# Attention with routed feed-forward on one core: head 0 and 1's first loads issued by ScalarE, and the leading searches moved into the first stage

## The edit

ScalarE issues the loads of heads 0 and 1, spread over the four steps of groups 5 and 6 (6, 6, 3 and 3 issues), behind its other work of each step; the first of them waits for the stores of the first batch element. The end of stage A now searches all five leading tiles of head 1 (EARLY is 21 instead of 18). Behind tile 15 VectorE works out head 0's shift, behind tile 17 TensorE transposes it and VectorE copies it out, and ahead of tile 20 ScalarE issues the three transfers that put it into the stack. Stage B's opening sequence of searches is gone; its slots begin at once.

```diff
-AHEAD = 2
-EARLY = KT + AHEAD
+EARLY = KT + LEAD
...
+def load_stack_part(engine, parts_dram, fold_dram, q_st, k_st, f_st, signal, h, b, first, r):
...
+    qa, ka = PAIRS[r]
+    to = slice(first + r * DH, first + (r + 1) * DH)
+    own = slice(b * L, (b + 1) * L)
+    engine.dma_start(q_st[to, :], rows(parts_dram, qa, 0, own)).then_inc(signal, 16)
+    engine.dma_start(k_st[to, :], rows(parts_dram, ka, 1, own)).then_inc(signal, 16)
+    if first == 0:
+        engine.dma_start(f_st[to, :], rows(fold_dram[:, :, b], ka, 0, slice(0, 2 * QCOLS))).then_inc(signal, 16)
...
+def load_high_folds(engine, fold2_dram, f_st, signal, h, r):
+
+    of = fold2_dram[PAIRS[r][1]].rearrange("(e h d) n -> e h d n", e=2, h=H)[:, h]
+    engine.dma_start(f_st[HALF + r * DH:HALF + (r + 1) * DH, :], of).then_inc(signal, 16)
...
         @block.sync
                 G, g = group(i, s), s // MB % 2
-                if G == GROUPS + 1:
-
-                    for k in range(2):
-                        sp.wait_ge(parts_out[k], 16 * PARTS * GROUPS // 2)
-                        sp.wait_ge(fold_out[k], 16 * PARTS * KD * GROUPS // 2)
-                if G - GROUPS - 1 in (0, 1):
-
-                    n = G - GROUPS - 1
-                    load_stacks(sp, parts_dram, fold_dram, q_st[n], k_st[n], f_st[n], stack_in[n], n, 0)
-                    load_high_folds(sp, fold2_dram, f_st[n], high_in[n], n)
...
         @block.scalar
+            def load_early(i, s):
+
+                n = group(i, s) - GROUPS - 1
+                if n not in (0, 1):
+                    return
+                if s % MB == n == 0:
+                    for k in range(2):
+                        act.wait_ge(parts_out[k], 16 * PARTS * GROUPS // 2)
+                        act.wait_ge(fold_out[k], 16 * PARTS * KD * GROUPS // 2)
+                for first, r in (((0, 0), (0, 1)), ((0, 2), (HALF, 0)), ((HALF, 1),), ((HALF, 2),))[s % MB]:
+                    load_stack_part(act, parts_dram, fold_dram, q_st[n], k_st[n], f_st[n], stack_in[n], n, 0, first, r)
+                    if first:
+                        load_high_folds(act, fold2_dram, f_st[n], high_in[n], n, r)
...
                 if s % MB == 1 and group(i, s) + 1 < GROUPS:
                     scale_tables(group(i, s) + 1)
+                if exists(i, s):
+                    load_early(i, s)
...
+            def load_first_shift():
+
+                act.wait_ge(shift_read, 1)
+                for a in range(SHIFTS):
+                    act.dma_start(q_st[0][HALF + RS + a:HALF + RS + a + 1, :].rearrange("a (t q) -> a t q", q=P),
+                                  shift_rows[a * KT:(a + 1) * KT, :]).then_inc(shift_in, 16)
+
             for qt in range(EARLY):
+                if qt == SHIFT_AT + 2:
+                    load_first_shift()
                 act.wait_ge(pair_mm, 2 * qt + 1)
...
         @block.vector
+                if qt == KT - 1:
+                    dve.wait_ge(near_read, KT)
+                    for step in range(6):
+                        shift_chain(dve, nc, step, 0, chunk_max[0], shift, neg_max, shift_rest, shift_step, None, None)
+                if qt == SHIFT_AT - 1:
+                    dve.wait_ge(shift_mm, 1)
+                    nc.vector.tensor_copy(shift_rows[:], turned_ps[0:SHIFTS * KT, 0:P]).then_inc(shift_read, 1)
...
         @block.tensor
+                if qt == SHIFT_AT - 1:
+                    pe.wait_ge(shift_step, 6)
+
+                    pe.wait_ge(near_read, SHIFT_AT - 1)
+                    nc.tensor.transpose(turned_ps, shift[:], ident_h[:]).then_inc(shift_mm, 1)
...
 stage_b, each engine's opening:
-            for qt in range(EARLY, KT + LEAD):
-                for j in range(QC):
-                    first_bank_free(pe, k)
-                    search(k, qt // KT, qt % KT, j, first_uses[k])
-                    k += 1
-                if qt == EARLY:
-                    first_bank_free(pe, k)
-                    turn_shift(0, k)
-                    k += 1
             bodies(pe, slot_work)
```

More of the change, by code:

```diff
@@ L135, in routed_attention_kernel @@
         counts = keep("counts", [P, (TILES + 1) * T])
+        neg_max = keep("neg_max", [P, KT])
+        shift_rest = keep("shift_rest", [P, 2, KT])
+        shift_rows = keep("shift_rows", [SHIFTS * KT, P], F16)
+        shift_step = top.enter_context(nc.semaphore("shift_step"))
+        shift_read = top.enter_context(nc.semaphore("shift_read"))
+        shift_in = top.enter_context(nc.semaphore("shift_in"))
         stage_a(nc, x, w_qkv, b_qkv, w_out, b_out, sigs_t, wqk_cols, bqk_cols, bv_cols, rope, ident, rank, dispatch, token_id,
                 units, own_head, parts_dram, fold_dram, fold2_dram, xn_dram, v_sb, onehot, ident_sb, ident_h, wout_sb, bout_row, dispatch_sb,
-                id_sb, q_st, k_st, f_st, stack_in, vh, shift, ones, before, chunk_max, exp_scale, counts)
+                id_sb, q_st, k_st, f_st, stack_in, vh, shift, ones, before, chunk_max, exp_scale, counts,
+                neg_max, shift_rest, shift_rows, shift_step, shift_read, shift_in)
         ffn_sb = v_sb
@@ L152, in routed_attention_kernel @@
                 o_moved, rden_done, rden_out, rden_in, normed, rden_dram, onehot, ident_sb, ident_h,
-                dispatch_sb, id_sb, q_st, k_st, f_st, stack_in, vh, shift, ones, before, chunk_max, exp_scale, counts)
+                dispatch_sb, id_sb, q_st, k_st, f_st, stack_in, vh, shift, ones, before, chunk_max, exp_scale, counts,
+                neg_max, shift_rest, shift_rows, shift_step, shift_read, shift_in)
         stage_c(nc, out, o_t, rden_t, o_acc, den, rden, o_moved, rden_done, rden_out, rden_in, normed, rden_dram,
@@ L160, in folded, with rows, load_stacks @@
     return qt % 4 != 0
-def load_stacks(sp, parts_dram, fold_dram, q_st, k_st, f_st, signal, h, b):
-    def rows(dram, a, which, h, cols):
+def load_stack_part(engine, parts_dram, fold_dram, q_st, k_st, f_st, signal, h, b, first, r):
+    def rows(dram, a, which, cols):
         return dram[a, which * D:(which + 1) * D].rearrange("(e h d) n -> e h d n", e=2, h=H)[:, h, :, cols]
-    for first in (0, HALF):
[L169 to L182, removed]
+    qa, ka = PAIRS[r]
[5 more added lines that the diff above has]
+        engine.dma_start(f_st[to, :], rows(fold_dram[:, :, b], ka, 0, slice(0, 2 * QCOLS))).then_inc(signal, 16)
+def load_stacks(engine, parts_dram, fold_dram, q_st, k_st, f_st, signal, h, b):
+    for first in (0, HALF):
+        for r in range(len(PAIRS)):
+            load_stack_part(engine, parts_dram, fold_dram, q_st, k_st, f_st, signal, h, b, first, r)
+def load_high_folds(engine, fold2_dram, f_st, signal, h, r):
+    of = fold2_dram[PAIRS[r][1]].rearrange("(e h d) n -> e h d n", e=2, h=H)[:, h]
+    engine.dma_start(f_st[HALF + r * DH:HALF + (r + 1) * DH, :], of).then_inc(signal, 16)
 def take_rden(dve, nc, slot, u, den, rden, o_moved, rden_done, rden_out):
@@ L193, in take_rden, with shift_chain @@
     nc.vector.reciprocal(rden[a][:], den[a][:]).then_inc(rden_done, 1)
+def shift_chain(dve, nc, step, slot, maxima, shift, neg_max, shift_rest, shift_step, wide_read, last_read):
+    part = [shift[:, a * KT:(a + 1) * KT] for a in range(SHIFTS)]
+    if step == 0:
+        if last_read is not None:
+            dve.wait_ge(wide_read, last_read)
+        ins = nc.vector.tensor_reduce(neg_max[:], maxima[:], AX_X, ALU.max, negate=True)
+    else:
+        dve.wait_ge(shift_step, slot * 6 + step)
+        if step == 1:
+            ins = nc.vector.tensor_scalar(part[0], neg_max[:], 1.0 / SHIFT_UNITS[0], None, ALU.mult)
+        elif step == 2:
+            ins = nc.vector.scalar_tensor_tensor(shift_rest[:, 0, :], part[0], -SHIFT_UNITS[0], neg_max[:],
+                                                 ALU.mult, ALU.add)
+        elif step == 3:
+            ins = nc.vector.tensor_scalar(part[1], shift_rest[:, 0, :], 1.0 / SHIFT_UNITS[1], None, ALU.mult)
+        elif step == 4:
+            ins = nc.vector.scalar_tensor_tensor(shift_rest[:, 1, :], part[1], -SHIFT_UNITS[1], shift_rest[:, 0, :],
+                                                 ALU.mult, ALU.add)
+        else:
+            ins = nc.vector.tensor_scalar(part[2], shift_rest[:, 1, :], 1.0 / SHIFT_UNITS[2], None, ALU.mult)
+    ins.then_inc(shift_step, 1)
 def move_o(sp, slot, o_acc, o_t, o_moved):
@@ L237, in stage_a @@
             units, own_head, parts_dram, fold_dram, fold2_dram, xn_dram, v_sb, onehot, ident_sb, ident_h, wout_sb, bout_row, dispatch_sb,
-            id_sb, q_st, k_st, f_st, stack_in, vh, shift, ones, before, chunk_max, exp_scale, counts):
+            id_sb, q_st, k_st, f_st, stack_in, vh, shift, ones, before, chunk_max, exp_scale, counts,
+                neg_max, shift_rest, shift_rows, shift_step, shift_read, shift_in):
     BODY = 2 * MB
@@ L312, in stage_a @@
         place_ps, bias_ps = pair_ps[0][:, 0:GROUP], pair_ps[0][:, GROUP:2 * GROUP]
+        turned_ps = pair_ps[1][:, 0:GROUP].bitcast(F16)[:, 0:P]
```

(53 more changed lines are left out.)

## The computation

```python
xn = layernorm(x)                                  # x: (2, 2048, 256) float32
q, k, v = heads(xn @ w_qkv + b_qkv)                # 16 heads of 16
q, k = rope(q), rope(k)
o = softmax(q @ k.T / sqrt(16)) @ v
att = o @ w_out + b_out
idx = argmax(xn @ sign(tile_sigs).T)               # one of 8 experts for each token
ffn = (xn @ W[idx]) + b[idx]
out = x + att + ffn
```

## Baseline

| what | value |
|---|---|
| time, median of 3 | 1486.17 us (1485.0 to 1486.28) |
| profiled execution | 1485.69 us, span 1483.9 us |
| mean granted TensorE clock | 0.98 |
| busy: TensorE, VectorE, ScalarE | 93%, 82%, 86% of the span |
| TensorE, VectorE, ScalarE busy, 100 to 110 us | 7.55, 7.94, 6.78 us |
| the same, 110 to 120 us | 8.49, 8.49, 5.81 us |
| the same, 130 to 140 us | 2.50, 1.25, 4.35 us |
| the same, 170 to 180 us | 6.79, 7.12, 3.67 us |
| granted clock 140 to 150, 170 to 180, 190 to 200 us | 0.50, 0.50, 1.00 |
| last projection of stage A ends | 127.1 us |
| head 0's shift chain on VectorE (six instructions) | 165.46 to 167.17 us |
| load of x issued by ScalarE (512 KB) | 0.37 us of issue |

### Its profile

The page is one execution under the profiler, slowest core; times in us unless marked ns, Lnnn a source line. Parts: engine busy times, 40 slices in busy tenths (PEclk is TensorE's granted clock), DMA queues, the critical chain, the costliest instruction groups (busy, mean ns, idle before and its releaser), DMA issues. The chain is left out here.

```text
span 1483.9 us, 33763 instructions
## 1 busy us (share of the span) xinstructions
PE 1378.8 (93%) x13020; PEld 451.8 (30%) x13020; DVE 1224.0 (82%) x2624; ACT 1281.6 (86%) x1631; POOL 341.9 (23%) x421
## 2 busy tenths in 40 slices
PE   5886799999999999999999999999999999998998
PEld 3452122223222232222322322223222222232226
DVE  5887898888888888888888888888888888888803
ACT  5654599999999899999999999999999999997991
POOL 2774135200110031001110211001100310004761
PEclk9997599999999999999999999999999999999999
DMA  5453201211221122112111122112211211113443
GB/s 181 152 175 113 93 28 47 75 47 55 68 62 51 47 64 63 50 47 60 55 56 44 54 68 62 51 47 61 67 49 48 59 55 51 35 39 122 74 64 121
DMA packets 81214, 102.35 MB, mean 69 GB/s; under 512 B 24353, under 2 KB 64689, under 8 KB 80542
## 3 DMA queue, kind: packets, MB, share of 16 engines
q1 hardware_dynamic: 63180, 69.15, 14.1%
q0 software_dynamic: 13296, 27.35, 8.0%
q10 hardware_dynamic: 4578, 3.71, 0.9%
HBM read 69.84 MB, written 25.46 MB: 64 GB/s over the span
## 5 line engine op out<-in xcount | busy, mean ns | idle before, releaser
L1280 ACT ACTIVATE probs<-st_ps 128x1024 f32<-128x1024 f32 x1024 | 1016.0, 1035 | 16.8 <-PE st_ps L1494 6.7
L1307 DVE TENSOR_REDUCE chunk_max<-wide_ps 128x1 f32<-128x512 f32 x1234 | 819.2, 685 | 150.3 <-PE wide_ps L1484 142.0
L1509 PE MATMUL o_ps<-probs,vh 128*32 128x256 f32 x8192 | 656.3, 392 | 18.5 <-ACT o_acc L1266 18.4
L1494 PE MATMUL st_ps<-q_st,k_st 51*128 51x512 f16 x2048 | 633.6, 384 | 0.0
L1484 PE MATMUL wide_ps<-k_st,q_st 48*128 48x512 f16 x1234 | 436.7, 385 | 7.9 <-DVE chunk_max L1307 4.4
L1484 PE MATMUL wide_ps<-f_st,q_st 48*128 48x512 f16 x742 | 285.3, 385 | 16.5 <-DVE chunk_max L1307 11.4
L1246 ACT ACTIVATE apart_abs<-wide_ps 128x512 f32<-128x512 f32 x371 | 225.5, 608 | 82.2 <-PE wide_ps L1484 55.8
L1509 PEld LDWEIGHTS o_ps<-probs,vh 128*32 128x32 f32 x8192 | 161.4, 108 | 367.5 <-issue 316.8
L1313 DVE CUSTOM_DVE_ANT_0 fold_sum<-wide_ps,apart_abs 128x512 bf16<-128x512 f32 x371 | 252.3, 680 | 2.1 <-PE wide_ps L1484 2.0
L1484 PEld LDWEIGHTS wide_ps<-k_st,q_st 48*128 48x128 f16 x1234 | 110.9, 93 | 303.9 <-issue 208.5
L1184 POOL COPY vh<-v_sb 128x256 f32<-128x256 f32 x32 | 12.5, 397 | 766.4 <-ACT o_acc L1266 758.1
(11 more groups left out here) (150 smaller groups left out, 748.0 us busy)
## 6 DMA issues: line engine op xcount, KB each, us to landing
q_st<-qk_parts SPq DMA_DIRECT2D x192, 64.0 KB
k_st<-qk_parts SPq DMA_DIRECT2D x192, 64.0 KB
qk_parts<-parts SPq DMA_DIRECT2D x16, 512.0 KB, 3.4
ffn_sorted<-y_tile SPq DMA_DIRECT2D x40, 128.0 KB, 2.0
xn<-xn_sb SPq DMA_DIRECT2D x8, 512.0 KB, 3.1
o_t<-o_acc SPq DMA_DIRECT2D x128, 32.0 KB
rden_t<-rden SPq DMA_DIRECT2D x32, 128.0 KB, 2.7
v_sb<-in_L_attn_x_dram SPq DMA_DIRECT2D x4, 1024.0 KB, 10.4
```

What stands on the lines that cost most here:

```text
L1280: nc.scalar.activation(probs[kt % P_BUFS][:, half * (L // 2):(half + 1) * (L // 2)], st_ps[half][:], ACT.Exp, scale=scale).then_inc(exp_do ...
L1307: nc.vector.tensor_reduce(maxima[:, qt, j:j + 1], wide_ps[k % WIDE][:], AX_X, ALU.max).then_inc(wide_read, 1)
L1494: mm = nc.tensor.matmul(st_ps[half][:, c * 512:(c + 1) * 512].rearrange("p (c q) -> p c q", c=2), k_st[u][HALF:HALF + RA, kt * P:(kt + 1) ...
L1509: last = nc.tensor.matmul(o_ps[VW * c:VW * (c + 1), half * OQ:(half + 1) * OQ], vh[u][:, kt, :], probs[kt % P_BUFS][:, q:q + OQ], start=(k ...
```

## Measured

Run time went up by 0.56%.

| | before | after |
|---|---|---|
| median, 7 runs each | 1486.28 us | 1496.08 us (1492.56 to 1498.03) |
| ratio to before | | 1.0056, 95% interval 1.0041 to 1.0071 |
| span of the profiled execution | 1483.9 us | 1496.2 us |
| group 6's transposed tile copied, starts | 101.31 us | 110.31 us |
| group 7's transposed tile copied, starts | 114.38 us | 128.39 us |

A forecast was written before the change was run, and what follows sets the result against it. The prediction took ScalarE to bound the stage where the change acts: the search starts 7 us later, less 0.5 us gained before the first exponential, so 6.5 us slower, 1492.5 us, range 1485.5 to 1498.

The forecast's parts named there:

- The copy's delay: End of stage A: ScalarE's copy of group 7's transposed tile ends near 131.5 us instead of 115.5, behind 33 issues.
- The step that failed: End of stage A: the change removes ScalarE's 8.48 us wait for group 5's stores, blamed on SyncE issuing head 0's loads first.
- the handover: From the early searches to the first exponential: 9.5 us gained against about 9 paid, leaving 0.5 us gained.
- The paid side: Early searches: three more tiles 3.7 us, shift calculation 1.7, transpose 1.5, shift transfers nearly 2; about 9 us in all.
- the shift's three issues: Early searches: ScalarE's issuing of the three transfers that put head 0's shift into the stack costs nearly 2 us.
- the chain: Early searches: working out head 0's shift costs 1.7 us.
- the bubble around the transpose: Early searches: a gap of 1.5 us around the transpose of head 0's shift.
- The strongest other outcome: Loads on ScalarE: at 0.37 us an issue, search near 134.5 us, kernel about 1482 us; 0.14 was the chance of faster.

## Review

### Why the prediction was right in its direction and too low in its size

The forecast was 1492.5 us, between 1485.5 and 1498, slower by 6.5 us. The kernel took 1496.08 us, 9.8 above the median before (ratio 1.0056, 1.0041 to 1.0071).

**The main cause.** ScalarE issues the loads of heads 0 and 1 among its casts and copies, and TensorE, VectorE and the stores all wait for these; the loads in flight then delay the landing of stores that ScalarE itself waits for. With the loads given back to SyncE and everything else kept, the kernel took 1484.85 us, 0.9976 of before (0.9966 to 0.9986); with the loads moved to ScalarE and nothing else, 1498.61 us, 1.0063 of before (1.0044 to 1.0082). In the changed kernel the first search starts at 147.96 us instead of 136.24.

**What the 11.7 us consist of.** ScalarE's copy of the transposed tile of group 7, the last group of 512 tokens, starts 14.0 us later (128.39 against 114.38); TensorE cannot project the group before it. From there to ScalarE's last copy before its wait it takes 13.8 us instead of 12.1, and its wait for the stores of group 5's parts, whose buffer it needs again, is 4.5 us instead of 8.5: 14.0 + 1.7 - 4.0.

**The copy's delay.** The prediction made it from a wait for the folds up to 97.5 us and 33 issues of 0.64 us, and put the copy's end at 131.5. The wait ended at 97.33, most issues took 0.60 with 0.03 between and the last three of the 33 up to 0.94, and the copy ended at 129.5. The prediction held that idle time was too short to hide the issues. That was too strict: with the loads at SyncE and 36 issues with hardly any bytes added on ScalarE, 19 us in all, the copy moved by 4.2 us. The rest of the delay is the 4.5 us wait for folds, issues that were longer by 3.2 us in all (the 33 took 20.7 us, those with hardly any bytes 17.5), and TensorE's slower start after its first idle time, four matmuls in 3.78 us instead of 1.88. Taken at full size these come to 13.8 of the 14.0 us, an estimate from the traces, since such delays need not add; no run took the fold wait away alone. A start two steps later did remove it, but the issues then grew to as much as 2.21 us and the time stayed at 1496.96 us.

**The step that failed.** The prediction said that the change removes ScalarE's wait for group 5's stores, which it put down to the 18 loads that SyncE issued ahead of them. The wait was not removed: 4.50 us of the 8.48 were left. The order of issue was not all of it. In the kernel before, the two stores also took 8.4 and 10.2 us to land, behind head 0's loads, where group 4's two, of the same size, had taken 3.0 and 3.2 us before any of these loads was issued. In the changed kernel the stores' data come late from ScalarE's casts, so the stores were issued at 127.7 and 129.3 us, and beside head 1's loads they took 4.8 and 17.5 us to land. With head 1's loads left to SyncE behind those stores they landed within 3.1 us, the wait was gone, the search started at 139.57 us and the time was 1489.47 us (ratio 1.0001, 0.9989 to 1.0012). So, by the middles of these ratios, head 1's half of the loads costs about 8 us and head 0's about 4. The prediction left out both the 4.5 us of waiting and the 1.7 us of slower projections, and set the search at 143 instead of 148. That the total missed by only 3.3 us (6.5 forecast, 9.8 measured) is in part luck: the search came 4.7 us later than forecast, and the handover gained 3.0 us more than forecast.

**Loads delay stores of another queue.** The stores of the folds landed after at most 2.3 us in the changed kernel, where the loads wait for them. With the wait put behind the first six loads, so that these were in flight beside the stores, it took up to 8.6 us. In the changed kernel the loads ran at 51 GB/s on 0.13 of the DMA engines, about two of 16. The Trainium skill, page "DMA: Bandwidth & Descriptors", section "Issuing engines are not separate DMA queues", says that transfers started by different engines run on the same 16 DMA engines and interleave, and that starting them from several engines only saves issue time. The trace agrees: moving the loads to another engine's queue did not part them from the stores. The same page, in "Why a DMA increments its semaphore by 16 and not by 1", says that a transfer is split over the largest number of engines, at most 16, that divides the slowest dimension (not of size 1) of both patterns. These loads have 16 rows on one side and an outer dimension of two on the other, so by that rule it would be two engines; the share of 0.13 agrees.

**The handover.** This is the stretch from the early searches, at the end of the first stage, to the first exponential of the second. The prediction gave the moved searches a gain of 0.5 us: 9.5 gained, 9 paid. Measured were 9.8 gained (2.7 us from the last early search to the first exponential, against 12.5) and 6.3 paid (a search of 35.0 us against 28.7). The paid side was mis-sized: the shift's three issues held up VectorE by 0.5 us, not 2; the six instructions that work out the shift (the chain) took 1.2 us, not 1.7; the bubble around the transpose was 0.9 us, not 1.5. With the loads at SyncE and the searches moved, the kernel is 0.24% faster than before, about 3.6 us, which fits the 3.5 us.

**The strongest other outcome** was an issue of 0.37 us, as for the large load of x, with a time of about 1482 us. None of the loads of heads 0 and 1 took under 0.59 us to issue. That time was also set too low: 1.7 us of an earlier search, 0.5 of the handover and 0.9 of three shorter issues give about 1483 by the prediction's own terms.

**What stays open.** The first exponential is 8.2 us later, the end of the profiled execution 12.3; the medians are 9.8 apart, and the profiled execution of the changed kernel, 1498.03 us, is the longest of its seven. Slots 1 and 2 of the second stage (32 slots, counted from 0, one for each batch element and head) took 1.8 and 0.5 us longer, and slot 29, where x is read again, 1.6. Slot 29 varied from 44.0 to 47.4 us among all the kernels profiled, slot 1 from 37.7 to 39.5, in no order that the change would explain. No run looked into this.

### What to carry to other kernels

An engine that computes pays for issuing a transfer in its own order: the wait ahead of it as well as the issue. Idle time hides the issue where the work behind it is not yet needed, but a wait stops everything behind it, and issues can grow (to 2.21 us here). Before moving loads to another queue, look at which transfers they share the DMA engines with and who waits for those, and move the two halves of a change one at a time: here one was worth 0.24% and the other cost 0.63%.

### What the runs showed of the hardware that was not expected

- An issue is not a fixed cost. The same 64 KB load took about 0.60 us to issue on ScalarE among the first 30 loads of the changed kernel (0.75 for the very first), 1.22 us at 128 us of it, and 2.21 us in the kernel that began its loads two steps later, after 21 others within 16 us. Why it grows no run here shows.
- Loads on 0.13 of the DMA engines hold up a store from another queue: 8.6 us to land instead of 2.3 for a store of 128 KB, 17.5 instead of 3.1 for one of 512 KB.
- After 7.26 us of idle time TensorE took 3.78 us for four matmuls that take 1.88 otherwise; the granted clock was 0.50 from 104 to 116 us, the lower of its two levels (1.2 and 2.4 GHz), and 1.00 from 117 to 121 us.
